# Local attention layers: V's early copy projected by TensorE, maxima placed in the banks of values and scores, a new order of the fine chunks

**Profiler page.** How to read it: one execution, slowest core, us unless ns; L and a number is a source line. 1 busy time by engine, 2 the same in 40 slices (tenths; PEclk the granted TensorE clock), 3 DMA queues, 4 the chain that set the end, 5 groups by cost and what they waited for, 6 DMA issues and landing times. The chain is left out here.

```text
span 5825.6 us, 215489 instructions
## 1 busy us (share of the span) xinstructions
PE 4827.3 (83%) x90306; PEld 3628.3 (62%) x90306; DVE 4201.3 (72%) x6116; ACT 3581.2 (61%) x5848; POOL 2549.2 (44%) x2473
## 2 busy tenths in 40 slices
PE   8997996788878788888887899788888888888887
PEld 3334442677767677776776433677777677777776
DVE  7876655777777677777775787777777777777775
ACT  5784654565656566666655578565666656666655
POOL 1101100555555555555554110565555555555553
PEclk8997997899999999999998899899999999999999
DMA  0000000211111111111111000111111111111111
GB/s 13 2 2 6 2 3 8 56 38 44 42 37 45 41 39 42 40 46 37 38 49 27 4 2 2 55 39 44 41 38 48 39 38 42 43 42 38 43 45 32
DMA packets 145026, 187.80 MB, mean 32 GB/s; under 512 B 36501, under 2 KB 125873, under 8 KB 134809
## 3 DMA queue, kind: packets, MB, share of 16 engines
q1 hardware_dynamic: 144024, 173.57, 11.2%
HBM read 68.26 MB, written 1.05 MB: 12 GB/s over the span
## 5 line engine op out<-in xcount | busy, mean ns | idle before, releaser
L1754 POOL TENSOR_TENSOR cross<-raw,tab_b 128x512 f32<-128x512 f32 x768 | 1150.9, 1523 | 248.6 <-ACT raw L1628 245.5
L740 DVE TENSOR_REDUCE arena<-PS 128x1 f32<-128x512 f32 (+3 forms) x1408 | 828.4, 646 | 218.8 <-PE PS L553 132.6
L691 ACT ACTIVATE arena<-PS 128x1024 f32<-128x1024 f32 (+1 forms) x704 | 668.7, 968 | 201.5 <-PE PS L576 126.1
L1760 POOL CAST kT_b<-kT 128x512 bf16<-128x512 f32 x384 | 236.8, 617 | 1248.5 <-ACT kT L1681 1248.5
L1865 DVE TENSOR_TENSOR rot<-rot,inv_norm 128x1024 f32<-128x1024 f32 x384 | 653.2, 1701 | 164.1 <-ACT inv_norm L1644 151.7
L1628 ACT COPY raw<-PS 128x512 f32<-128x512 f32 x768 | 444.6, 594 | 467.6 <-PE PS L1485 434.1
L1842 DVE TENSOR_TENSOR rot<-PS,tab_a 128x512 f32<-128x512 f32 x768 | 504.5, 685 | 269.6 <-ACT raw L1628 186.9
L1432 PE MATMUL PS<-qT,kT 64*64 64x32 f32 x24576 | 439.2, 223 | 193.8 <-issue 193.5
L1858 DVE TENSOR_TENSOR rot<-rot,cross 128x1024 f32<-128x1024 f32 x384 | 537.2, 1399 | 44.2 <-POOL cross L1754 31.1
L1485 PE MATMUL PS<-w_qk_high,x_high 128*128 128x256 f32 x1536 | 490.9, 320 | 86.9 <-ACT kT L1681 30.6
L1432 PEld LDWEIGHTS PS<-qT,kT 64*64 64x64 f32 x24576 | 411.9, 139 | 204.6 <-issue 204.2
(11 more groups left out here) (259 smaller groups left out, 11946.1 us busy)
## 6 DMA issues: line engine op xcount, KB each, us to landing
V_early<-V SPq DMA_DIRECT2D x96, 768.0 KB, 5.7
w_qk<-in_w_pairs SPq DMA_DIRECT2D x196, 128.0 KB, 2.1
V_early<-V SPq DMA_DIRECT2D x96, 224.0 KB, 5.9
w_v<-in_w_pairs SPq DMA_DIRECT2D x100, 128.0 KB, 2.2
w_o<-in_w_out_pairs SPq DMA_DIRECT2D x192, 64.0 KB, 1.8
xs<-staged SPq DMA_DIRECT2D x24, 224.0 KB, 2.5
w<-in_L_ffn_W SPq DMA_DIRECT2D x12, 341.0 KB
q_parts<-max_rows SPq DMA_DIRECT2D x192, 2.0 KB
```

The costliest lines, as they stand in the source:

```text
L691: nc.scalar.activation(PT[u % 6].rearrange("p (a n) -> p a n", a=2)[:, :, first_q:512], PS[:, 2 * (u % 2):2 * (u % 2) + 2, first_q:512], A ...
L740: nc.vector.tensor_reduce(maxima[:, 2 * m + h, qt, kh:kh + 1], bank[:, 0:keys_of(qt, kh)], AX.X, ALU.max).then_inc(bank_free, 1)
L1754: nc.gpsimd.tensor_tensor(dst[:, :, :, o:o + 32], src[:, :, :, other:other + 32], tab[:, :, o:o + 32].unsqueeze(2).broadcast_to([128, 8, 2 ...
```

**Old kernel.**

| what | before |
| --- | --- |
| time, median of 3 (lowest, highest) | 5846.18 us (5837.85, 5848.25) |
| the profiled execution: its time, its span | 5827.37 us, 5825.6 us |
| its mean granted TensorE clock | 0.922 of full speed |
| TensorE matmul busy | 4827.3 us (83%) |
| VectorE busy | 4201.3 us (72%) |
| ScalarE busy | 3581.2 us (61%) |
| GpSimd busy | 2549.2 us (44%) |
| raw copies, four to a position (L1628) | 768 in the span, 144 between 1500 and 2300 us |
| V_early moves (a pair of DMAs to two positions) | 96 of 768 KB, 96 of 224 KB, landing after 5.7 and 5.9 us |

**Task.**

```python
def look(t):                       # each window of 32 also sees the window before it
    p = jnp.pad(t, ((0, 0), (0, 0), (1, 0), (0, 0), (0, 0)))
    return jnp.concatenate([p[:, :, :nw], p[:, :, 1:]], axis=3)

def attn_layer(x, Wqkv, qs, ksc, Wo):          # 16 heads of 64
    q, k, v = split(x @ Wqkv)
    q, k = l2norm(q) * qs, l2norm(k) * ksc     # then rotated by cos, sin and scale
    sim = einsum(q windows, look(k)) * 8       # 32 queries against 64 keys, masked
    out = softmax(sim) @ look(v)
    return out @ Wo

for i in range(6):
    x = attn_layer(shift_tokens(x), ...) + x
    x = ffn_layer(shift_tokens(x), ...) + x
```

**Change tried.** V_early is now projected by TensorE like V, from columns of x that lie 32 tokens earlier, and copied from its bank by ScalarE; the two DMAs, their semaphore and the two zeroed strips are gone. A pair of pairs so has eight V fills (0 to 3 early, 4 to 7 the others) instead of four, spread over other slots. The maxima go into banks 6 and 7 (first half) and 4 and 5 (second half) instead of four fills of the rotating banks, and wait for the previous item's quotients and logarithms instead. The orders of ScalarE and VectorE and the slots of Y, K, q, A and X change, and the values come after slot 2 on TensorE. The list of semaphore names, with `max_full` and `max_found` new and `v_moved` gone, is left out of the diff.

```diff
@@ -1199,12 +1199,12 @@
             a, bb, oo, yy, ff = present(l, b, p)
             names = []
             if yy:
-                names += {1: ['Y0'], 2: ['Y1']}.get(slot, [])
+                names += {0: ['Y0'], 1: ['Y1']}.get(slot, [])
             if a:
-                values_of = {0: {5: [0, 1], 1: [2, 3]}, 7: {}}.get(p, {5: [0], 1: [1]} if p % 2 else {5: [2], 1: [3]})
-                names += [f"V{f}" for f in values_of.get(slot, ())] + {2: ['K0'], 3: ['q0'], 4: ['K1', 'q1']}.get(slot, [])
+                values_of = {0: {0: [0, 1], 5: [2, 3], 1: [4, 5], 3: [6, 7]}, 7: {}}.get(p, {5: [0], 2: [1], 3: [2, 3]} if p % 2 else {0: [4], 5: [5, 6], 1: [7]})
+                names += [f"V{f}" for f in values_of.get(slot, ())] + {2: ['K0', 'q0'], 4: ['K1', 'q1']}.get(slot, [])
             if ff:
-                names += {(3, 3): ['N0'], (3, 4): ['N1'], (5, 2): ['A0'], (5, 3): ['A1', 'A2'], (5, 4): ['A3'], (6, 1): ['A4'], (6, 2): ['A5'], (6, 3): ['Z0'], (6, 4): ['Z1'], (7, 5): ['X0'], (7, 2): ['X1'], (4, 1): ['G0', 'G1', 'G2', 'G3', 'G4', 'G5']}.get((p, slot), [])
+                names += {(5, 3): ['A0', 'A1', 'A2'], (5, 4): ['A3'], (6, 1): ['A4'], (6, 2): ['A5'], (4, 1): ['G0', 'G1', 'G2', 'G3', 'G4', 'G5'], (3, 3): ['N0'], (3, 4): ['N1'], (7, 1): ['X0'], (7, 3): ['X1'], (6, 3): ['Z0'], (6, 4): ['Z1']}.get((p, slot), [])
             return names
 
         def fills_of(l, b, p):
@@ -1213,8 +1213,6 @@
             names = []
             names += ["Q0"] if a else []
             names += ["Q1"] if a else []
-            names += ["x0", "x1"] if bb else []
-            names += ["x2", "x3"] if bb else []
             names += ["Q2"] if a else []
             names += ["Q3"] if a else []
             names += late_names(l, b, p, 0)
@@ -1360,10 +1358,6 @@
                                 v_weights(l, j + 2)
                             else:
                                 v_weights(following, j - 2)
-                            taken_apart(sp, l, b, p, "V3")
-                            need_apart(sp, pv_full, it - 2)
-                            sp.dma_start(V_early[j % 2][32:128, :, :], V[j % 2][0:96, :, :]).then_inc(v_moved, 16)
-                            sp.dma_start(V_early[j % 2][0:32, 1:UNITS, :], V[j % 2][96:128, 0:UNITS - 1, :]).then_inc(v_moved, 16)
 
                 qk_weights(0, 0)
                 sp.dma_start(base_a[:, :, :], I["c_rot_a"].rearrange("p (t n) -> p t n", t=BT)).then_inc(bases_in, 16)
@@ -1395,8 +1389,11 @@
 
                 def maximum(l, b, p, g):
                     r, par = item(l, b, p) - 1, (p + 1) % 2
+                    if isinstance(l, int) and l == 0 and (b, p, g) == (0, 1, 0):
+                        pe.wait_ge(set_low, 8)
                     need(pe, cast_done, r * 4 + (2 * g + 2))
-                    banks = [bank_for(l, b, p, f"x{2 * g + h}") for h in range(2)]
+                    need(pe, (o_done, ln_done)[g], r)
+                    banks = [PS[:, (6, 4)[g] + h, :] for h in range(2)]
                     if not isinstance(l, int):
                         pe.sem_inc(passed, 1)
                     for u in range(2):
@@ -1411,7 +1408,7 @@
                                 last = nc.tensor.matmul(banks[h][64 * u:64 * u + 64, KB * i:KB * i + KB], qT_b[par][64 * h:64 * h + 64, at:at + 64],
                                                         kT_b[par][64 * h:64 * h + 64, at:at + KB], start=False, stop=True,
                                                         tile_position=(64 * h, 64 * u), skip_group_check=True)
-                    last.then_inc(full, 2)
+                    last.then_inc(max_full, 1)
 
                 def scores(l, b, p, r):
                     par = (p + 1) % 2
@@ -1450,8 +1447,6 @@
                     pair = (p + 7) % 8
                     need(pe, exp_done, r + 1)
                     need(pe, o_done, r)
-                    if p % 2 == 1:
-                        need(pe, v_moved, (r + 2) * 16)
                     if not isinstance(l, int):
                         pe.sem_inc(passed, 1)
                     for m in range(UNITS):
@@ -1487,9 +1482,7 @@
                     last.then_inc(full, 1)
 
                 def max_rows(l, b, p):
-                    need(pe, ln_done, item(l, b, p) - 1)
-                    for n in range(4):
-                        taken(pe, l, b, p, f"x{n}")
+                    need(pe, max_found, item(l, b, p) * 4)
                     nc.tensor.matmul(PS[:, 4, 0:128], max_parts[:, :], ident_b[:, :], start=True, stop=True).then_inc(max_turned, 1)
 
                 def outputs(l, b, p, f):
@@ -1519,9 +1512,10 @@
                             if f == 0:
                                 need(pe, wv_split, phi * 8 + (8 + 2 * j + 2))
                             bank = bank_for(l, b, p, name)
-                            for c in range(2 * f, 2 * f + 2):
+                            back = QC if f < 4 else 0
+                            for c in range(2 * (f % 4), 2 * (f % 4) + 2):
                                 for n, (m, w) in enumerate(PRODUCTS):
-                                    last = nc.tensor.matmul(bank[:, 256 * (c % 2):256 * (c % 2) + 256], x_parts[b][m][:, PAD + 128 * c:PAD + 128 * c + 128], wv_parts[w][:, :],
+                                    last = nc.tensor.matmul(bank[:, 256 * (c % 2):256 * (c % 2) + 256], x_parts[b][m][:, PAD - back + 128 * c:PAD - back + 128 * c + 128], wv_parts[w][:, :],
                                                             start=n == 0, stop=n == 2)
                             last.then_inc(full, 1)
                         elif kind in "Kq":
@@ -1591,11 +1585,11 @@
                     if bb:
                         scores(l, b, p, r)
                     late(l, b, p, 1)
+                    late(l, b, p, 2)
                     if bb:
                         if isinstance(l, int) and l == 0 and (b, p) == (0, 1):
                             pe.wait_ge(set_low, 8)
                         values(l, b, p, r)
-                    late(l, b, p, 2)
                     late(l, b, p, 3)
                     late(l, b, p, 4)
 
@@ -1676,7 +1670,8 @@
                         if kind == "V":
                             if isinstance(l, int) and l == 0 and (b, p, f) == (0, 0, 0):
                                 act.wait_ge(consts_made, 4)
-                            nc.scalar.copy(V[(p + 1) // 2 % 2][:, 2 * f:2 * f + 2, :].rearrange("p c n -> p (c n)"), bank).then_inc(bank_free, 1)
+                            kept, c = (V_early, V)[f // 4][(p + 1) // 2 % 2], 2 * (f % 4)
+                            nc.scalar.copy(kept[:, c:c + 2, :].rearrange("p c n -> p (c n)"), bank).then_inc(bank_free, 1)
                         elif kind == "K":
                             nc.scalar.copy(kT[p % 2][:, PAD + 512 * f:PAD + 512 * f + 512], bank).then_inc(bank_free, 1)
                         elif kind == "q":
@@ -1703,24 +1698,25 @@
                     if a:
                         raw_copy(l, b, p, 0)
                         raw_copy(l, b, p, 1)
+                        raw_copy(l, b, p, 2)
                         square(l, b, p, 0)
-                        raw_copy(l, b, p, 2)
                         raw_copy(l, b, p, 3)
-                    late(l, b, p, 0)
                     if bb:
                         rows_in(r)
+                    late(l, b, p, 0)
+                    late(l, b, p, 5)
                     if a:
                         inverse_norm(l, b, p, 0)
-                        square(l, b, p, 1)
-                    late(l, b, p, 5)
                     if bb:
                         exps(r)
+                    if a:
+                        square(l, b, p, 1)
                     late(l, b, p, 1)
                     if a:
                         inverse_norm(l, b, p, 1)
+                    late(l, b, p, 2)
                     if bb:
                         denominators(r)
-                    late(l, b, p, 2)
                     late(l, b, p, 3)
                     late(l, b, p, 4)
 
@@ -1791,7 +1787,7 @@
                                                     ALU.subtract).then_inc(nl_done, 1)
                     if a:
                         if p % 2 == 0:
-                            need(pool, full, fill(l, b, p, "V3") + 1)
+                            need(pool, full, fill(l, b, p, "V7") + 1)
                             split_v(phi * 4 + (4 + p // 2 + 1))
                     if a and b == 1 and p == 0:
                         need_apart(pool, ff_in, l * 96 + 96)
@@ -1816,7 +1812,6 @@
                     for k in (kT[m], kT_b[m]):
                         nc.gpsimd.memset(k[:, 0:PAD], 0.0).then_inc(zeroed, 1)
                         nc.gpsimd.memset(k[:, PAD + N:XW], 0.0).then_inc(zeroed, 1)
-                    nc.gpsimd.memset(V_early[m][0:32, 0, :], 0.0).then_inc(zeroed, 1)
                 nc.gpsimd.memset(xs[0:1, 1, 0, :], 0.0).then_inc(zeroed, 1)
                 pool.wait_ge(zeroed, ZEROED)
                 pool.wait_ge(loaded, 80)
```

(24 more changed lines are left out.)

**Predicted.** TensorE, 82% busy in the local layers, was taken as the bound. Per 800 us, 51 - 41 - 30 + 8 = -12 us, over 5.3 such stretches about -65 us: 5780 us predicted, range 5620 to 5900.

**Outcome.** The edit saved 2.5% of the run time.

The changed kernel takes 5694.5 us (median of 4; 5690.95 to 5699.77) against 5844.28 us for the kernel before on the same chip: a ratio of 0.9745, 95% interval 0.9729 to 0.9762, or about -150 us. The prediction was 5780 us, -65 us.

A forecast was written before the change was run, and what follows sets the result against it.

The forecast's parts named there:

- the price of the projection: Local layers, TensorE: projecting the early copy adds 426 matmuls at 0.12 us, 51 us in each 800 us.
- The moves: TensorE's scores and values: 30 of 62 us of unnamed stalls per 800 us vanish, read as instruction fetch queueing behind moves.
- The banks: Mask matmuls: their wait for VectorE to empty the bank the maxima take over goes, 41 us less per 800 us.
- The new wait for quotients: Maxima: they now need the previous quotients and logarithms, with less work covering that chain; 8 us added per 800 us.
- The way to a slower kernel: Stalls are not from moves and stay, new quotients wait replaces the old: +35 us per 800, about 6030 us; slower 0.26.

**Why the direction was right and the size was not.**

The main cause of the measured 150 us: the two DMAs that moved V into V_early cost about 2% of the kernel (ratio 0.9792 without them alone, 5711 us against 5823 by the medians), and computing the copy on TensorE instead, 272 us of matmuls by their pace, cost only 1.1% in the changed kernel (ratio to the kernel before 0.9639 without the projection, 0.9745 with it, so some 62 us). The maxima's banks and the new order together gave the rest: 1.5 points where the projection was still out, 2.1 on top of it. The four steps in turn, in points of ratio: moves out -2.1, projection in +1.6, banks -1.4, order -0.7, together -2.55.

**The step that failed: the price of the projection.** I priced it at the full pace of its matmuls, 51 us in each 800 us or 272 us over the layers, "all of it on TensorE". It measured 62 us (give or take 20) in the changed kernel and 88 us in the orders of before. Two things paid the difference, both read from the profiles with and without it. First the waits: TensorE's waits summed to 710 us with the projection and 829 us without, since its matmuls ran where TensorE had stood waiting for the last normalisation (163 us without, 90 us with), for the copy of the turned maxima (75 and 12 us) and for nothing named at the masks (51 and 30 us). Second the clock: with the projection the mean granted clock was 0.949 and without it 0.933, which is 171 us less at the lower of its two levels; by half of that, an estimate, it is worth some 86 us, or some 70 us by the medians of all executions. (Without the projection half of the values are computed from zeros; no run separates what that does to the clock.) The sum had no term for the clock or for the gaps. Computing the projection a second time in the same places cost 135 us: the waits fell by another 114 us, but the clock rose only to 0.951 to 0.953, worth under 20 us. So gaps and clock together made the first dose cheap, and almost only the gaps helped the second.

The Trainium skill, "TensorE: Matmul & The Clock Gate", Part 1, says that the throttled clock is the default and that activity releases it. The trace agrees: with the orders and banks of the changed kernel, adding the projection took the clock between 1500 and 2300 us from 0.94 to 0.99. Fewer stalls alone did little: taking out the moves cut 91 us of waits, and the mean clock went from 0.922 to 0.927.

**The moves.** I took back 30 us of unnamed stalls in each 800 us, 160 us over the layers, for the moves, by the reading that TensorE's instruction fetch queues behind them. Taking out the moves alone gave 112 us: right in kind, too large. The stalls in scores and values fell from 278 to 204 us, and 12 long ones are left in the scores. The long stalls follow a move (31 of 35 end 6.7 to 9.2 us after one), and the DMA packets bear the reading out: all 163 stalls of 0.3 us or more in scores and values end 1.15 to 1.80 us after a 16 KB packet of instructions has landed, and in the 1 to 4 us after a move's issue only one such packet starts, where some 37 would by their mean spacing; 83 start in the 2 us that follow. The moves are not the whole of it, as the same kind of stall is there without them. The Trainium skill, "Runtime: NRT & Kernel Launch", section "Instruction fetch mechanics", says that a sequencer fetches its next page through a DMA queue of its own while it executes, at a cost that is mostly hidden. The trace agrees on the queue, packets of instructions on a queue of their own, but not on the cost: 278 us of stalls in two groups of matmuls.

**The banks.** I took off the whole wait of the mask matmuls for a bank, 41 us in each 800 us, and gave back 8 us, some 176 us net over the layers. The wait did vanish, but alone, with moves and old order kept, the banks made the kernel 76 us slower (5899 us): VectorE finds the maxima in its old order, so 153 us of the 224 us wait stood one step later, where the maxima are turned, and the stalls in the scores rose by 90 us, nearly all the long ones close behind a move, with the clock down to 0.910. With the moves gone and the projection in, the same banks gave 75 us, and the new order, in which VectorE takes the maxima after one cosine product instead of two, cut the wait at the turn from 151 to 16.5 us. The orders of TensorE and ScalarE changed along with it, and together they gave another 0.7 points; much of the wait came back elsewhere, at the transposes above all (30 to 90 us), so that all waits fell by 31 us. Why the stalls grow when banks and moves meet was not isolated.

**The new wait for quotients.** I gave back 8 us in each 800 us for the wait of the maxima for the previous quotients, 43 us over the layers. It was 19.8 us over the span, half of the term; another 20.6 us, which the sum did not name, went to the casts that the maxima are computed from. The way to a slower kernel, in which the stalls stay and the projection is paid in full, did not happen.

In sum: moves, banks and order were forecast at -336 us with the new wait taken off (41 + 30 - 8 us in each 800 us) and gave some -245 us (4.2 points); the projection was forecast at +272 us and cost some 94 us in that same chain of steps. The first error hid half of the second, and the forecast came out 85 us above the time. The direction was the small difference of two large terms that were both too large; that their errors partly cancelled was luck.

**What to carry to other kernels.**

Price added TensorE work in a kernel with many short waits by what it does to the waits and the granted clock, not by its pace alone: matmuls that wait for little else cost here a quarter to a third of their pace in the first dose (62 and 88 of 272 us), in which the mean clock rose by 0.013 and 0.016, and half of it in the second (135 us), in which it rose by 0.004. Large moves between SBUF tiles cost more than the wait for them: the direct wait was 9.7 us, taking them out gave 112 us, since packets of instructions start late behind them. And a freed buffer moves a wait along the fixed order of the engine that is late; test it together with the order, since the same banks cost 76 us in one setting and gave 75 us in another.

**What was not expected of the hardware.**

The mean granted clock rose with the amount of TensorE work at the same orders and banks: by the medians of all executions 0.9355 without the early projection, 0.9485 with it, 0.9525 with it twice; and in the orders of before, without moves, 0.9275 without it and 0.943 with it. The unnamed stalls within the scores shrank along with it, from 105 to 51 us, when the projection was computed twice, although this adds instructions to be fetched (772 packets of them against 753). What makes a fetch late where no move is near was not isolated.
